# Attention with the values of two key tiles in one run, six buffers of exponentials, and shared ones

### What is the reference?

```python
x = x + L0(groupnorm(x))     # 6 heads of 16: softmax(q k' * SCALE + rel_h + rel_w) v over 1024 x 1024, qkv bias, projection + bias
t = t + L1(layernorm(t))     # 6 heads of 16: causal softmax attention over 1024 tokens, projection
t = t + FFN(layernorm(t))    # 4 experts 96 -> 384 -> 96 with exact gelu, the top 2 by softmax gate, renormalized
```

### What was edited?

Values are multiplied for two key tiles in one run, after the scores of the next even tile (and at the end of the pair). `probs` has six buffers instead of four. In the values tile, two heads of a pair share one block of ones: head 0 reads columns 0 to 31 (values, ones), head 1 columns 16 to 47 (ones, values), and the gather swaps its two sources for head 1. The tables of relative positions that only the setup needs lie in `lb`, and the residual of q lies in `xnt` (layer 0) or `au` (layer 1) instead of a tile of its own.

```diff
+P_BUFS = 6
...
-        resid = sb("resid", [C, T])
...
-        vs = [sb(f"v{l}", [P, NT, NH, 2 * HD]) for l in (0, 1)]
-        probs = sb("probs", [P, 4, T])
+        vs = [sb(f"v{l}", [P, NT, PAIRS, 3 * HD]) for l in (0, 1)]
+        probs = sb("probs", [P, P_BUFS, T])
...
+        relf, relr = (lb[:, n * 2 * WIN:(n + 1) * 2 * WIN].rearrange("p (a w) -> p a w", a=2) for n in (0, 1))
+        rell = lb[:, 4 * WIN:5 * WIN].bitcast(BF16).rearrange("p (a w) -> p a w", a=2)
...
-        res_of = (resid, il)
+        res_of = ((xnt, il), (au, il))
...
-                            last = mm(psO[j:j + 2 * HD, a - c * HALF:HALF], v[:, kt, 2 * p + hh, :],
-                                      probs[:, (2 * kt + hh) % 4, a:(c + 1) * HALF], start=kt == 0, stop=kt == end - 1)
+                            last = mm(psO[j:j + 2 * HD, a - c * HALF:HALF], v[:, kt, p, hh * HD:(hh + 2) * HD],
+                                      probs[:, ((p * NT + kt) * 2 + hh) % P_BUFS, a:(c + 1) * HALF], start=kt == 0, stop=kt == end - 1)
...
-                        if kt >= 1:
+                        if kt >= 2 and kt % 2 == 0:
+                            values(p, kt - 2)
                             values(p, kt - 1)
                         between()
...
+                    values(p, NT - 2)
                     values(p, NT - 1)
...
-                            act.wait_ge(p_used, upto("p_used", it, st, max(n - 3, 0)))
+                            act.wait_ge(p_used, upto("p_used", it, st, max(n + 1 - P_BUFS, 0)))
                             q0 = q_from(layer, kt)
-                            A(probs[:, n % 4, q0:T], psT[:, t_slot(ts, m), q0:T], ACT.Exp).then_inc(t_free, 1)
+                            A(probs[:, n % P_BUFS, q0:T], psT[:, t_slot(ts, m), q0:T], ACT.Exp).then_inc(t_free, 1)
```

More of the change, by code:

```diff
@@ L317, in build @@
         b2s = sb("b2s", [C, NE])
-        relf = sb("relf", [C, 2, WIN])
-        relr = sb("relr", [C, 2, WIN])
-        rell = sb("rell", [C, 2, WIN], BF16)
         relt = sb("relt", [C, 2, WIN], BF16)
@@ L416, in gather @@
                         rows, cols = slice(h * HD, (h + 1) * HD), slice(c * HALF, (c + 1) * HALF)
-                        sp.dma_start(au[rows, cols], ot[j:j + HD, p, :]).then_inc(au_in, 16)
-                        sp.dma_start(lb[rows, cols], ot[j + HD:j + 2 * HD, p, :]).then_inc(au_in, 16)
+                        a, b = (j + HD, j) if hh else (j, j + HD)
+                        sp.dma_start(au[rows, cols], ot[a:a + HD, p, :]).then_inc(au_in, 16)
+                        sp.dma_start(lb[rows, cols], ot[b:b + HD, p, :]).then_inc(au_in, 16)
             def spill_levels(it, st):
@@ L939, in keep_values @@
                 act.wait_ge(t_full, upto("t_full", it, stage, n + 1))
-                A(vs[layer][:, 4 * b:4 * b + 4, :, 0:HD],
-                  psT[:, t_slot(stage, n), 0:4 * C].rearrange("p (t h d) -> p t h d", t=4, h=NH),
+                pairs = vs[layer][:, 4 * b:4 * b + 4].rearrange("p t g (s d) -> p (t g) s d", d=HD)
+                A(pairs[:, :, 0:3:2], psT[:, t_slot(stage, n), 0:4 * C].rearrange("p (g s d) -> p g s d", s=2, d=HD),
                   ACT.Copy).then_inc(ta_free, 1)
@@ L953, in levels_b @@
                     act.wait_ge(t_free, upto("t_free", it, stage, freed))
-                A(split[:, s, 1, :], res_of[s][0:C, :], ACT.Copy).then_inc(lvl2, 1)
+                A(split[:, s, 1, :], res_of[layer][s][0:C, :], ACT.Copy).then_inc(lvl2, 1)
             def levels_c(it, stage, s):
@@ L1144, in level3 @@
                     pool.wait_ge(lvl2, upto("lvl2", it, stage, s + 1))
-                    nc.gpsimd.tensor_tensor(split[:, s, 2, :], res_of[s][0:C, :], split[:, s, 1, :],
+                    nc.gpsimd.tensor_tensor(split[:, s, 2, :], res_of[stage == "mix"][s][0:C, :], split[:, s, 1, :],
                                             ALU.subtract).then_inc(lvl3, 1)
@@ L1205, in constants @@
                 ready(V.tensor_copy(mask_k[:, :], probs[:, 0, P:2 * P]))
-                for ones in (vs[0][:, :, :, HD:2 * HD], vs[1][:, :, :, HD:2 * HD]):
-                    ready(V.memset(ones, 1.0))
+                for v in vs:
+                    ready(V.memset(v[:, :, :, HD:2 * HD], 1.0))
                 ready(V.memset(mx[0][:, :, :, :], -BIG))
@@ L1267, in residual @@
                     dve.wait_ge(att_ready, upto("att_ready", it, stage, 0))
-                V.scalar_tensor_tensor(out=res_of[s][0:C, :], in0=psT[0:C, t_slot(stage, n), :],
+                V.scalar_tensor_tensor(out=res_of[layer][s][0:C, :], in0=psT[0:C, t_slot(stage, n), :],
                                        scalar=(1.0, SCALE)[s], in1=split[:, s, 0, :], op0=ALU.mult,
@@ L1432, in mix @@
                         dve.wait_ge(lvl2, upto("lvl2", it, st, 2))
-                        V.tensor_tensor(split[:, 1, 2, :], res_of[1][0:C, :], split[:, 1, 1, :],
+                        V.tensor_tensor(split[:, 1, 2, :], res_of[1][1][0:C, :], split[:, 1, 1, :],
                                         ALU.subtract).then_inc(lvl3_k1, 1)
```

### Where does the old version spend its time?

One profiled execution on the slowest core, in us unless ns is written; L12 is line 12 of the kernel. 1 busy time (PEld: TensorE's weight loads), 2 busy tenths in 40 slices (PEclk: granted clock), 3 DMA queues, 4 the chain that ended last, 5 costly groups with the idle time before them and its releaser, 6 DMA issues.

```text
span 2107.2 us, 25342 instructions
## 1 busy us (share of the span) xinstructions
PE 1847.2 (88%) x9408; PEld 742.6 (35%) x9408; DVE 1248.2 (59%) x2508; ACT 1119.8 (53%) x1423; POOL 144.7 (7%) x69
## 2 busy tenths in 40 slices
PE   2697589998899988998899988999889988999858
PEld 1132233343234433343333432344333433334323
DVE  5671676546764667636765467636676466744631
ACT  2256345674456744675456744567345745555433
POOL 3000002000020000200020000200002000200000
PEclk7599599999999999999999999999999999999979
DMA  6416400354016320263003440163202630002100
GB/s 139 58 35 110 75 12 19 86 66 83 11 30 116 68 39 18 51 101 68 21 19 86 66 83 11 30 116 70 37 19 51 101 68 15 17 11 59 27 11 8
DMA packets 55699, 110.98 MB, mean 53 GB/s; under 512 B 17686, under 2 KB 18903, under 8 KB 54040
## 3 DMA queue, kind: packets, MB, share of 16 engines
q1 hardware_dynamic: 54040, 109.06, 27.5%
q10 hardware_dynamic: 1536, 0.30, 0.1%
HBM read 61.82 MB, written 34.60 MB: 46 GB/s over the span
## 4 chain that ended last, share of the span: by engine, by line
PE 68%; DVE 18%; ACT 5%; DMA 4%; issue 3%; SPq 1%; POOL 1%; ACTq 0%; DVEq 0%; POOLq 0%
PE psOM L645 16%; PE psS L591 12%; PE psT L620 8%; DVE mx L1279 8%; PE psT L621 7%; PE psT L755 6%; PE psS L769 4%; PE psT L623 4%; DVE mrow L1381 3%; PE psT L541 3%; DVE qb L1408 2%; DVE x L1390 1%; PE psT L550 1%; DMA qr<-negb 1%; PE psT L800 1%
## 5 line engine op out<-in xcount | busy, mean ns | idle before, releaser
L1006 ACT ACTIVATE probs<-psT 128x1024 f32<-128x1024 f32 (+7 forms) x768 | 622.7, 837 | 524.3 <-PE psT L621 258.2
L1279 DVE TENSOR_REDUCE mx<-psS 128x1 f32<-128x512 f32 (+3 forms) x1152 | 704.9, 643 | 286.2 <-PE psS L591 217.2
L621 PE MATMUL psT<-qb,kb 97*128 97x512 f32 x768 | 415.6, 585 | 0.0
L645 PE MATMUL psOM<-probs,v 128*32 128x512 f32 (+3 forms) x2688 | 383.3, 558 | 11.6 <-ACT probs L1006 11.6
L591 PE MATMUL psS<-ka,qa 128*128 128x512 bf16 x768 | 298.8, 400 | 38.9 <-DVE mx L1279 19.8
L620 PE MATMUL psT<-qa,ka 128*128 128x512 bf16 x768 | 296.8, 386 | 11.8 <-DVE resid L1268 5.1
L755 PE MATMUL psT<-xf,w1s 97*128 97x512 f32 x384 | 187.8, 623 | 2.1 <-DVE mrow L1381 1.8
L623 PE MATMUL psT<-qr,kr 97*128 97x512 bf16 (+3 forms) x576 | 184.2, 349 | 4.3 <-DMA qr<-negb 3.3
L1408 DVE TENSOR_TENSOR qb<-psOM,qa 32x768 fp32r<-32x768 f32 x128 | 121.8, 952 | 101.6 <-ACT qa L1046 99.7
L769 PE MATMUL psS<-probs,w2s 128*96 128x512 f32 x384 | 180.7, 596 | 0.8 <-ACT att L1071 0.8
L591 PEld LDWEIGHTS psS<-ka,qa 128*128 128x128 bf16 x768 | 71.5, 97 | 308.8 <-DVE mx L1279 244.3
(11 more groups left out here) (146 smaller groups left out, 1651.3 us busy)
## 6 DMA issues: line engine op xcount, KB each, us to landing
scr<-split SPq DMA_DIRECT2D x32, 576.0 KB, 4.4
scr<-qb SPq DMA_DIRECT2D x16, 768.0 KB, 6.8
qr<-scr SPq DMA_DIRECT2D x48, 192.0 KB, 6.5
au<-ot SPq DMA_DIRECT2D x192, 32.0 KB, 2.0
lb<-ot SPq DMA_DIRECT2D x192, 32.0 KB, 2.0
qr<-scr SPq DMA_DIRECT2D x48, 128.0 KB, 4.4
kr<-scr SPq DMA_DIRECT2D x48, 128.0 KB, 7.3
qa<-scr SPq DMA_DIRECT2D x32, 128.0 KB, 3.7
```

Of the source, the lines that this page charges most:

```text
L621: last = mm(o[:, a:b], kb[:, h, ks], qb[:, h, a:b], start=False, stop=True)
L645: last = mm(psO[j:j + 2 * HD, a - c * HALF:HALF], v[:, kt, 2 * p + hh, :], probs[:, (2 * kt + hh) % 4, a:(c + 1) * HALF], start=kt == 0, s ...
L1006: A(probs[:, n % 4, q0:T], psT[:, t_slot(ts, m), q0:T], ACT.Exp).then_inc(t_free, 1)
L1279: V.reduce_max(mx[layer][:, p % 2, (h % 2) * NT + t, kc:kc + 1], psS[:, s_bank(st, fill), 0:max_cols(layer, t, kc)], AX).then_inc(s_free, 1)
```

### How long did it take before?

| | |
|---|---|
| time, median of 3 | 2108.75 us (2106.65 to 2112.81) |
| the profiled execution, span | 2107.2 us |
| TensorE matmul busy | 1847.2 us (88%) |
| VectorE busy | 1248.2 us (59%) |
| ScalarE busy | 1119.8 us (53%) |
| values matmuls (line 645), busy | 383.3 us, 2688 records |
| chain that ended last | TensorE 68%, VectorE 18%, ScalarE 5%, DMA 4% |

### What did the forecast say?

The prediction took TensorE to set the pace in attention, with layer 1 partly waiting for VectorE's maxima. 2108.75 us less 14 (layer 0) and 3 (layer 1) gave about 2091 us, range 2074 to 2106.

### Did it help?

Change in run time: +1.1%.

The changed kernel takes 2130.66 us (2128.66 to 2134.43) beside 2110.78 us before in the same comparison: ratio 1.0106, 95% interval 1.0091 to 1.0121. It is slower by 20 us in the medians, by about 1%.

The account below looks back on a forecast made before the run.

Parts of the forecast that it names:

- A join saves 0.2 us of TensorE: Attention values steps: a chained second key tile adds 0.86 us instead of 1.00 + 0.09; 0.2 us saved per join.
- In layer 0 all of it lies on the path, 14 us saved: Layer 0 attention: TensorE runs almost without a gap, so 72 joins x 0.2 us save 14 us in full.
- Layer 1 gains 3 us: Layer 1 attention: TensorE waits for VectorE's maxima, so only 3 us of the layer's 14 are saved.
- the unlikely other side: Layer 1: VectorE idles 0.6 us more in each of 96 double runs, TensorE pays about 30, giving 2122 us; slower 0.07.
- Six buffers keep ScalarE ahead: Attention exponentials: six buffers were claimed to keep ScalarE ahead; no size given.
- Layouts cost nothing: Values and moved tiles: shared ones keep the matmul shapes, moved tiles only change addresses; no term in the sum.

Follow-up runs that it names:

- single order: Changed kernel with values put back to one key tile after each key tile's scores, layouts and buffers kept: 2109.05 us, ratio to before 0.9993.
- short maxima: Each attention row maximum reads 64 columns instead of up to 512: 2015.91 us with single values steps put back, 2011.75 us on the changed kernel.
- first two joins: Changed kernel with values 0 and 1 joined after tile 2, 2 and 3 after tile 4, the others single: 2115.06 us, ratio 1.0033.
- last join alone: Changed kernel with single steps after tiles 1 to 4, none after tile 5, values 4 and 5 joined after tile 6: 2113.00 us, ratio 1.0020.

### Why was the prediction wrong?

The cause of the outcome: VectorE, which takes the row maxima of the next head pair while TensorE works through this one, had no time to spare. In layer 1 it set much of the pace (the second pair took 26.09 us in the single order and 21.44 with short maxima). In layer 0 it stood so close behind TensorE (31.32 and 30.78 us in the first pair) that the joins made it the later engine. The new order of the values leaves VectorE idle longer at the joined runs, which costs in layer 1 and eats the saving in layer 0, and it moves one of eight values steps of a head pair behind the last maximum, where nothing hides it. With single values steps put back and nothing else changed, the kernel took 2109.05 us against 2130.66 us. With each maximum cut from 0.64 to 0.22 us, by reading 64 columns only, the joined order was no longer slower than the single one (2011.75 and 2015.91 us), and two key tiles of layer 0 took 8.07 us joined against 8.34 single.

- **A join saves 0.2 us of TensorE: right.** The forecast was 0.86 us for the second key tile of a run instead of 1.09. The values matmuls' busy time fell by 27.6 us for 144 joins, 0.19 us each, and a joined run holds the engine for 1.86 us, 0.86 more than the 1.00 of a single step. The Trainium skill, "TensorEngine Tiling (Array Packing)", section "Key Properties", says that a change of tiling mode drains the engine; by that rule fewer changes between 128*128 and 128*32 tiles save time, and the trace agrees with 0.19 us for each join.
- **In layer 0 all of it lies on the path, 14 us saved: wrong, and the step that failed first.** I took a TensorE without gaps for the only pacer and gave VectorE no term there. Two key tiles took 8.59 us before and 8.61 us after; the latter is VectorE's 11 maxima in 7.13 us without a pause, and 1.48 us in which it stands dry at the values run. It was right that TensorE set the time of most key tiles (one with five maxima took 4.06 us, and 4.05 with short maxima), but VectorE had no room to follow it down. Per inner image the three pairs of layer 0 took 92.81 us against 91.73 in the single order, so layer 0 lost about 9 us in place of gaining 14. The short waits of TensorE for a bank hardly show as idle, since a product's 0.39 us record outlasts its turn of about 0.23 us: TensorE stood at 99% busy (19.47 of 19.60 us) in a stretch of the kernel before in which two key tiles could still fall from 8.59 to 8.34 us with short maxima. The Trainium skill, "Perfetto Trace Analysis", section "Identifying the Most-Contended Engine", warns that TensorE's busy share is no good measure of how close a kernel is to roofline, and the trace agrees: its 99% don't show these 0.25 us.
- **Where the steps of a pair stand was left out.** The maxima of a pair end with key tile 5. Five values steps lay ahead of that point and three behind it; now four and four. With only the join that moves the step (values 4 and 5 after the scores of tile 6) and all others single, the kernel took 2113.00 us beside 2106.94; in its trace layer 0's pairs with maxima grew by 0.51 and 0.53 us, nearly as much as with all three (0.56 and 0.60), and an image's attention by 1.73 us. With short maxima all three joins together made these pairs 0.49 and 0.47 us shorter.
- **Layer 1 gains 3 us: wrong in sign, and the larger part of the loss.** I named the mechanism there, VectorE with two banks drained during a double run, and held it for small, or, at 30 us, for the unlikely other side. Two idle times of 0.63 and 0.90 us became one of 1.75, and in this pair the first two joins cost 0.55 us of idle time in all. Layer 1's attention grew by 2.05 us per inner image (65.72 to 67.77), about 16 us in eight images, of which 1.43 us comes with the first two joins alone; with only these the kernel took 2115.06 us beside 2106.94 before.
- **Six buffers keep ScalarE ahead: not where it mattered.** More `probs` buffers don't add score slots. Four score fills in a row wait for the exponentials of two slots: in the last pair of layer 0, without maxima, two key tiles took 6.01 us instead of 5.90. So this pair gained only 0.08 us from three joins. With short maxima the joins together brought 1.69 us per inner image (1.04 of it in layer 0, 0.58 in layer 1's first pair, where the clock varied), 13.5 us in eight, instead of 144 x 0.2 = 29 us, and in the total time 4.2 us, within what the measurement can tell from nothing.
- **Layouts cost nothing: right.** With six buffers, shared ones and moved tiles, but single values steps, the ratio to the kernel before was 0.9993 (0.9981 to 1.0006).

How it adds up: 3.13 us per inner image times 8 is 25 us, against 21.6 us measured between the two orders. The first two joins carry 1.35 us of the 3.13 and the last, with its moved step, 1.73. In the two profiled executions (2107.2 us single, 2129.7 us joined) the attention stages grew by 29.5 us, from 1238.0 to 1267.5. Most of what lies above 25 is in the last pair of the last image, which went from 12.53 to 15.80 us: there TensorE waited 0.62, 0.30 and 0.69 us for exponentials, without the values step that stood after the second wait in the single order, and its granted clock fell to 0.5 for a while (0.89 over the pair, against 1.00). The other two kernels that join the first two steps show the same fall (0.89), those that don't join them so show none. Outside attention the joined kernel was faster, 666.5 to 662.8 us in the stages between the attentions and 103.6 to 100.7 us ahead of the first. No edit touches the work of these stages; I ascribe the difference to the granted clock, which is argued from single profiled executions and not isolated by a run.

### What carries over to other kernels?

Work on an engine that another engine's work partly hides costs less where it stands than once it is moved past the end of that work. Here, in one pair of layer 0, moving a values step behind the last maximum took 0.72 us off the time up to that maximum and added 1.25 us after it. Before you regroup steps, count how many lie on each side of the last instruction of the pacer. A full TensorE row doesn't prove that time saved on TensorE is saved at all; look whether another engine works without a pause between its regular gaps, and how far its period lies below TensorE's. A run that makes the second engine's work shorter tells the two apart. Joining steps to save switches also makes the supply of every consumer lumpier, so the number of score slots and maximum banks, not only the buffers behind them, has to hold for the longer run.

### What did the runs show that was not expected?

The granted clock was not as even as the table before has it: 36 of its 40 slices, not 39, stood at 0.9 or more. TensorE's granted clock was 0.5 of full speed (1.2 of 2.4 GHz) for short stretches, and how many fell into the stages between attentions changed with edits elsewhere: with the last join alone two such stages took 84.4 and 84.5 us at a mean of 0.98, in the kernel before 85.9 and 86.1 us at 0.96, with equal work. In one of them the clock fell some 1.5 us after a run of 16 products of four columns, and the eight products then under way took 5.38 us; at the same place of the other kernel, after the same work, it did not fall and they took 3.68 us. Summed over the profiled executions, these stages took 656.8 us with the last join alone and 666.8 us before, which is more than the difference in the total times of the two kernels. Differences of a few us between variants of this kernel are therefore better read from stretches at full clock than from the total.
